# Weight pieces laid out by partition in a fused macaron block

## The diff under test

The host hands every weight over with each piece already in the order of the buffer: 128 partitions, each with its 4096 float32 numbers side by side (16 KB). A transfer of a piece therefore has 128 runs where it had 1024 of 2 KB (512 runs of 4 KB for Ws2). The values and the places on the chip stay the same for all pieces but Ws1, whose columns in a partition are now ordered by 128-column group first and then by chunk, so that the two matmuls that read it take their 128 columns from another place. Wq, Wk, Wv, Wo, W1, W2, Ws1 and Ws2 are concerned; x, the rows and the expert weights are not. The number, order, size and waits of the transfers are unchanged.

```diff
-def piece(w, r, c):
-    return w[1024 * r:1024 * r + 1024, 512 * c:512 * c + 512].rearrange("(c p) f -> p c f", p=128)
...
-        self.Wq_d = din("Wq", [D, D])
+        self.Wq_d = din("Wq", [2, 128, 4096])
...
-        self.Ws1_d = din("Ws1", [D, FE])
-        self.Ws2_d = din("Ws2", [FE, D])
+        self.Ws1_d = din("Ws1", [128, 4096])
+        self.Ws2_d = din("Ws2", [128, 4096])
...
+    def s1_tile(w, fc, dc):
+
+        return w[:, 1024 * fc + 128 * dc:1024 * fc + 128 * dc + 128]
...
-                m = te.matmul(K.bank(j % 2), K.ws1[:, dc, 128 * fc:128 * fc + 128], K.xnT1(dc, 512 * b, 512),
+                m = te.matmul(K.bank(j % 2), K.ws1(fc, dc), K.xnT1(dc, 512 * b, 512),
...
-    po.dma_start(K.ws1, K.Ws1_d.rearrange("(c p) f -> p c f", p=128)).then_inc(S.d_ws1, 16)
+    po.dma_start(K.VV[:, 16896:20992], K.Ws1_d).then_inc(S.d_ws1, 16)
     w.wait_ge(S.d_x[3], 16)
-    po.dma_start(K.ws2, K.Ws2_d.rearrange("(c p) f -> p c f", p=128)).then_inc(S.d_ws2, 16)
+    po.dma_start(K.VV[:, 20992:25088], K.Ws2_d).then_inc(S.d_ws2, 16)
     po.dma_start(K.sel[:, :], K.sel_d).then_inc(S.d_sel, 16)
     w.wait_ge(S.d_x[7], 16)
     for k in range(2):
-        po.dma_start(as8(K.slot(k)), piece(K.Wv_d, 0, k)).then_inc(S.d_wv, 16)
+        po.dma_start(K.slot(k), K.Wv_d[k]).then_inc(S.d_wv, 16)
...
         elif name[0] == "w1":
-            dst, src = as8(K.wcW1[name[1]]), piece(K.W1a_d, 0, name[1])
+            dst, src = K.wcW1[name[1]], K.W1a_d[name[1]]
...
+    def pieces(w):
+
+        a = w.reshape(-1, 8, 128, w.shape[1] // 512, 512)
+        return np.ascontiguousarray(a.transpose(0, 3, 2, 1, 4)).reshape(a.shape[0], a.shape[3], 128, 4096)
```

More of the change, by code:

```diff
@@ L152, in __init__ @@
         self.x0_d = din("x0", [T, D])
-        self.Wq_d = din("Wq", [D, D])
-        self.Wk_d = din("Wk", [D, D])
-        self.Wv_d = din("Wv", [D, D])
-        self.Wo_d = din("Wo", [D, D])
+        self.Wq_d = din("Wq", [2, 128, 4096])
+        self.Wk_d = din("Wk", [2, 128, 4096])
+        self.Wv_d = din("Wv", [2, 128, 4096])
+        self.Wo_d = din("Wo", [2, 128, 4096])
         self.cols_d = din("cols", [128, 56])
         self.ds_d = din("dsc0", [1, 1])
-        self.W1a_d = din("W1a", [D, FF])
-        self.W2a_d = din("W2a", [FF, D])
+        self.W1a_d = din("W1a", [8, 128, 4096])
+        self.W2a_d = din("W2a", [2, 4, 128, 4096])
         self.rows_d = din("rows", [6, D])
-        self.Ws1_d = din("Ws1", [D, FE])
-        self.Ws2_d = din("Ws2", [FE, D])
+        self.Ws1_d = din("Ws1", [128, 4096])
+        self.Ws2_d = din("Ws2", [128, 4096])
         self.W1e_d = din("W1e", [NE, D, FE])
@@ L231, in __init__ @@
         self.rp1 = r[:, 464:480]
-        self.ws1 = as8(self.VV[:, 16896:20992])
         self.ws2 = self.VV[:, 20992:25088].rearrange("p (c f) -> p c f", c=4)
@@ L255, in slot, with ws1 @@
         return self.RG[:, 4096 * (k % 4):4096 * (k % 4 + 1)]
+    @staticmethod
+    def s1_tile(w, fc, dc):
+        return w[:, 1024 * fc + 128 * dc:1024 * fc + 128 * dc + 128]
+    def ws1(self, fc, dc):
+        return self.s1_tile(self.VV[:, 16896:20992], fc, dc)
     def xnT1(self, dc, lo, n):
@@ L1310, in tensor_main @@
             c, nn = 512 * dc + 128 * lo, 128 * (hi - lo)
-            m = te.matmul(K.bank(P.bank_of[key])[:, 0:nn], as8(K.slot(kk))[:, dc, 128 * fc:128 * fc + 128],
+            m = te.matmul(K.bank(P.bank_of[key])[:, 0:nn], K.s1_tile(K.slot(kk), fc, dc),
                           K.xn3t(b)[:, c:c + nn], start=dc == 0, stop=dc == 7, skip_group_check=True)
@@ L2216, in pool_first @@
                 w.wait_ge(S.d_sp[i % 8], 32)
-            po.dma_start(as8(K.slot(2)), piece(K.Wk_d, 0, 0)).then_inc(S.d_wk0, 16)
+            po.dma_start(K.slot(2), K.Wk_d[0]).then_inc(S.d_wk0, 16)
         if k == ROW2 + 16:
@@ L2222, in pool_first @@
             w.wait_ge(S.turned2, 16)
-            po.dma_start(as8(K.slot(3)), piece(K.Wq_d, 0, 0)).then_inc(S.d_wq0, 16)
+            po.dma_start(K.slot(3), K.Wq_d[0]).then_inc(S.d_wq0, 16)
             for i in (12, 13):
@@ L2226, in pool_first @@
                 w.wait_ge(S.d_sp[i % 8], 32)
-            po.dma_start(as8(K.HT[:, :]), piece(K.Wk_d, 0, 1)).then_inc(S.d_wk1, 16)
+            po.dma_start(K.HT[:, :], K.Wk_d[1]).then_inc(S.d_wk1, 16)
 def pool_general(K, S, G, po, w, again):
@@ L2260, in pool_main @@
     w.wait_ge(S.v_mm, NV)
-    po.dma_start(as8(K.slot(4)), piece(K.Wq_d, 0, 1)).then_inc(S.d_wq1, 16)
+    po.dma_start(K.slot(4), K.Wq_d[1]).then_inc(S.d_wq1, 16)
     for i, name in enumerate(P.copies()):
         if name[0] == "wo":
-            dst, src = as8(K.wcWo[name[1]]), piece(K.Wo_d, 0, name[1])
+            dst, src = K.wcWo[name[1]], K.Wo_d[name[1]]
         elif name[0] == "w1":
-            dst, src = as8(K.wcW1[name[1]]), piece(K.W1a_d, 0, name[1])
+            dst, src = K.wcW1[name[1]], K.W1a_d[name[1]]
         elif name[0] == "w2":
-            dst, src = as8(K.wcW2[name[1], name[2]]), piece(K.W2a_d, name[2], name[1])
+            dst, src = K.wcW2[name[1], name[2]], K.W2a_d[name[1], name[2]]
         elif name[0] == "s1":
-            dst, src = as8(K.wcS1), K.Ws1_d.rearrange("(c p) f -> p c f", p=128)
+            dst, src = K.wcS1, K.Ws1_d
         else:
-            dst, src = K.wcS2.rearrange("p (c f) -> p c f", c=4), K.Ws2_d.rearrange("(c p) f -> p c f", p=128)
+            dst, src = K.wcS2, K.Ws2_d
         w.wait_ge(S.d_wc[i % 2], 16 * (i // 2))
@@ L2421 @@
                      r("L0_attn_ln2_g"), r("L0_attn_ln2_b")], axis=0)
+    def pieces(w):
+        a = w.reshape(-1, 8, 128, w.shape[1] // 512, 512)
+        return np.ascontiguousarray(a.transpose(0, 3, 2, 1, 4)).reshape(a.shape[0], a.shape[3], 128, 4096)
     cols = np.concatenate([r("L0_attn_" + k).reshape(-1, 128).T for k in ("bq", "bk", "b1", "bv")], axis=1)
     shared = {
-        "Wq": r("L0_attn_Wq"), "Wk": r("L0_attn_Wk"), "Wv": r("L0_attn_Wv"), "Wo": r("L0_attn_Wo"),
+        **{k: pieces(r("L0_attn_" + k))[0] for k in ("Wq", "Wk", "Wv", "Wo")},
         "cols": np.ascontiguousarray(cols),
         "dsc0": r("L0_attn_dist_scale").reshape(1, 1),
-        "W1a": r("L0_attn_W1"), "W2a": r("L0_attn_W2"),
+        "W1a": pieces(r("L0_attn_W1"))[0],
+        "W2a": np.ascontiguousarray(pieces(r("L0_attn_W2")).transpose(1, 0, 2, 3)),
         "rows": np.ascontiguousarray(rows),
-        "Ws1": r("L0_ffn_Ws1"), "Ws2": r("L0_ffn_Ws2"),
+        "Ws1": np.ascontiguousarray(r("L0_ffn_Ws1").reshape(8, 128, 4, 128).transpose(1, 2, 0, 3)).reshape(128, 4096),
+        "Ws2": np.ascontiguousarray(r("L0_ffn_Ws2").reshape(4, 128, 1024).transpose(1, 0, 2)).reshape(128, 4096),
         "W1e": r("L0_ffn_W1"), "W2e": r("L0_ffn_W2"),
```

## What the kernel has to compute

```python
x = x + 0.5 * ffn(layernorm(x))          # relu(x @ Ws1)**2 @ Ws2, plus experts weighted by
                                         # trunc(prob), which is 0 unless a probability is 1
x = x + attn(layernorm(x))               # q, k, v = x@Wq, x@Wk, x@Wv; 16 heads of 64; T = 2048
                                         # S = (q.k - dist_scale*|t-u|) / 8, key u masked for heads > u
                                         # x' = layernorm(tokens + softmax(S) v @ Wo + bo)
                                         # y = relu(x' @ W1 + b1) @ W2 + b2;  z = layernorm(y + x')
x = x + 0.5 * ffn(layernorm(x))          # the same Ws1, Ws2 again
```

## Where the time went without the edit

| what | value |
|---|---|
| median of 3 runs | 1264.4 us (1263.77 to 1274.86) |
| profiled execution, its own time | 1272.0 us |
| its span on the slowest core (core 3) | 1270.4 us |
| spans of the eight cores | 1249.6 to 1270.4 us |
| PE busy | 1163.3 us (92%) |
| DVE busy | 817.8 us (64%) |
| ACT busy | 722.9 us (57%) |
| DMA packets | 67767, 181.78 MB |

### Its profile

The page is one execution under the profiler, slowest core; times in us unless marked ns, Lnnn a source line. Parts: engine busy times, 40 slices in busy tenths (PEclk is TensorE's granted clock), DMA queues, the critical chain, the costliest instruction groups (busy, mean ns, idle before and its releaser), DMA issues.

```text
span 1270.4 us, 26954 instructions; the slowest of 8 cores (1249.6 to 1270.4 us)
## 1 busy us (share of the span) xinstructions
PE 1163.3 (92%) x10196; PEld 588.6 (46%) x10196; DVE 817.8 (64%) x1194; ACT 722.9 (57%) x758; POOL 28.4 (2%) x66
## 2 busy tenths in 40 slices
PE   1899779999997899999899999999999988999996
PEld 1445334444443564444355444446544433745454
DVE  5786515566565965658896555889656688725284
ACT  3664437766674676665487576458667643522332
POOL 1000010000000000000000000000000000000000
PEclk9999989999997999999999999999999998999998
DMA  9942469999999833222743233473223177945404
GB/s 207 244 163 84 100 101 120 111 111 162 137 134 194 187 109 103 98 95 94 244 130 131 79 105 109 130 231 118 105 72 133 67 220 269 333 157 199 166 18 152
DMA packets 67767, 181.78 MB, mean 143 GB/s; under 512 B 5150, under 2 KB 43044, under 8 KB 57512
## 3 DMA queue, kind: packets, MB, share of 16 engines
q1 hardware_dynamic: 39208, 150.47, 35.9%
q0 software_dynamic: 28416, 29.41, 20.2%
HBM read 178.86 MB, written 51.38 MB: 181 GB/s over the span
## 4 chain that ended last, share of the span: by engine, by line
PE 71%; DMA 10%; DVE 8%; issue 5%; ACT 4%; SPq 1%; DVEq 0%; ACTq 0%; POOL 0%; POOLq 0%
PE PS L1297 14%; PE PS L1281 14%; PE PS L1183 10%; PE PS L1225 9%; PE PS L1205 8%; PE PS L1261 4%; PE PS L1025 3%; DMA VV<-Ws 2%; DMA Y<-x1sp 2%; PE PS L1338 2%; DMA out<-KT 2%; PE PS L1058 2%; DVE EB L1597 2%; PE PS L1079 1%; DMA RG<-wcWo 1%
## 5 line engine op out<-in xcount | busy, mean ns | idle before, releaser
L1917 ACT ACTIVATE VV<-PS 128x2048 bf16<-128x2048 f32 x128 | 240.3, 1877 | 120.9 <-PE PS L1183 119.7
L1917 ACT ACTIVATE EB<-PS 128x2048 bf16<-128x2048 f32 x128 | 240.3, 1877 | 117.7 <-PE PS L1183 116.3
L1297 PE MATMUL PS<-RG,H 128*128 128x512 bf16 x1024 | 247.9, 380 | 0.0
L1281 PE MATMUL PS<-HT,RG 128*128 128x512 bf16 (+1 forms) x1216 | 234.7, 329 | 1.5 <-DVE H L1654 0.7
L1597 DVE TENSOR_TENSOR VV<-VV,DP 128x2048 bf16<-128x2048 bf16 x128 | 156.3, 1222 | 97.7 <-ACT VV L1917 97.2
L1597 DVE TENSOR_TENSOR EB<-EB,DP 128x2048 bf16<-128x2048 bf16 x128 | 156.2, 1220 | 43.8 <-ACT EB L1917 43.4
L1183 PE MATMUL PS<-QP,KT 64*128 64x512 bf16 x1024 | 157.1, 384 | 10.5 <-ACT VV L1917 5.0
L1281 PEld LDWEIGHTS PS<-HT,RG 128*128 128x128 bf16 x1216 | 105.5, 98 | 91.1 <-issue 38.6
L1297 PEld LDWEIGHTS PS<-RG,H 128*128 128x128 bf16 x1024 | 89.0, 98 | 114.9 <-issue 30.9
L1205 PEld LDWEIGHTS PS<-VV 128*128 128x128 bf16 x2048 | 79.5, 98 | 32.1 <-issue 9.8
L1205 PEld LDWEIGHTS PS<-VV,EB 128*128 128x128 bf16 x2048 | 77.7, 97 | 34.4 <-issue 13.9
(11 more groups left out here) (194 smaller groups left out, 1217.2 us busy)
## 6 DMA issues: line engine op xcount, KB each, us to landing
RG<-wcW SPq DMA_DIRECT2D x61, 1024.0 KB, 5.9
wcW<-W1a POOLq DMA_DIRECT2D x8, 1024.0 KB, 23.8
wcW<-W2a POOLq DMA_DIRECT2D x8, 1024.0 KB, 21.5
RG<-wcWo SPq DMA_DIRECT2D x6, 1024.0 KB, 11.6
Y<-x1sp SPq DMA_DIRECT2D x12, 512.0 KB, 8.7
XT<-x1sp SPq DMA_DIRECT2D x12, 512.0 KB, 6.5
KT<-zsp SPq DMA_DIRECT2D x12, 512.0 KB, 7.7
out<-KT SPq DMA_DIRECT2D x12, 512.0 KB, 3.4
```

The source lines that it names most:

```text
L1281: m = te.matmul(K.bank(P.bank_of[key])[:, 0:nn], as8(K.slot(kk))[:, dc, 128 * fc:128 * fc + 128], K.HT[:, 512 * dc + lo:512 * dc + lo + nn ...
L1297: m = te.matmul(K.bank(P.bank_of[key]), K.H1[:, 512 * g + 128 * tt:512 * g + 128 * tt + 128], as8(K.slot(kk))[:, g % 8, :], start=g == 0, ...
L1917: sc.activation(K.eb(k), K.PS[:, 0:2048], AF.Exp, bias=-12.0, scale=1.0).then_inc(S.exp, 1)
```

## Expected

After 60 us VectorE, then TensorE, was taken as the limit, so only the first stage's filling could shrink: 1264.4 - 6.4 (Ws1's wait) + about 2 (new waits for x) = 1260 us, 8 times in 10 between 1252 and 1268.

## Measured

Change in run time: +3.5%.

The changed kernel takes 1312.86 us (median of 4 runs) against 1264.96 us of the kernel before on the same chip: a ratio of 1.0354, 95% interval 1.0319 to 1.0389, or 47.9 us slower. One of the 4 runs fell into a slower state, in which the cores of one die have a lower clock and which the kernel before shows now and then too (1420.89 us): the ratios here leave such runs out, and the other three have a median of 1310.19 us, 45.2 us above the kernel before. The spans of the eight cores lie between 1292.1 and 1314.0 us, so all of them lose.

A forecast was written before the change was run, and what follows sets the result against it.

The forecast's parts named there:

- The copies during attention end no wait of TensorE that I count: Attention stage: the 20 weight copies to DRAM were taken to end no counted TensorE wait, so only the earlier filling could shrink.
- A packet is one run: All weight transfers: seven of eight runs of each piece were taken to go, and with them that share of packets.
- Ws1's wait of 6.4 us goes: First stage: TensorE's single wait for the first handed-over weights, 6.4 us for Ws1, would vanish.
- About 2 us of new waits for x: First stage: longer weight packets beside the 4 KB rows of x would add about 2 us of waits for x.
- the 4.4 us of the sum: Whole kernel: the net gain in 1264.4 - 6.4 + about 2 = 1260 us.
- 11.5 us of engine time given back by fewer packets: Four pieces of 1024 packets, 4096 x 0.045 / 16, would free 11.5 us of all engines; half was expected to show.
- The strongest way to the slower side: First stage: weights crowd out x tiles 8 to 15, VectorE's saturated stretch starts some 12 us later; 1270 us, no own chance.

## Afterwards

### Why the prediction was wrong

The prediction said 1260 us, within 1252 to 1268, and gave slower by over 1% a chance of 0.06. The changed kernel takes 1312.86 us.

**The main cause of the outcome.** The 20 weight copies from DRAM to DRAM, which fill the engines during attention, now move in packets of 32 KB written that last about 4.7 us, where they moved in packets of 1 KB. The same 16 engines serve SyncE's queue, and it gets only one to two packets in for each of these: 444 packets of 1 KB beside 352 of 32 KB from 190 to 300 us (1.2 to 1.3 to one on each of the eight cores), and 142 to 223 beside 91 to 97 from 335 to 365 us. A store of q is 128 packets of 1 KB, 8 for each engine, so behind packets of 4.7 us it would take 38 us (an estimate from these rows); the median of twelve such stores was 47.8 us, where it was 11.3 us before. The loads of wcWo (the copy of Wo) land after 103.7 us instead of 13.6, and TensorE stops for 35.8 us at once. With only the copies cut back to 1 KB packets, and the new layout and first stage kept, the kernel took 1266.33 us against 1269.6 us of the kernel before beside it (ratio 0.9966). With the new layout for Wo, W1 and W2 alone, which are only copied, and the old first stage, the loss was 2.6%.

The Trainium skill states the mechanism on its page "DMA: Bandwidth & Descriptors", section "Queues, rings and completion order": an engine goes round-robin between its queues, a packet at a time. By that rule, the trace agrees roughly: the turns of the two queues are near each other in number, 444 beside 352, and 740 packets of data beside 784 with 16 KB packets, while their bytes are not, 0.45 MB beside 12.19.

**Where the 47.9 us are.** The profiled executions differ by 43.6 us on their slowest cores (1270.4 and 1314.0 us). The matmuls that need wcWo first start at 344.1 us before and at 394.6 us after. The long wait is 35.8 of these 50.5 us. The other 14.7 us were lost earlier in small pieces: from 190 to 300 us alone TensorE is busy 102.66 us where it was 108.86 us, and it is back at 108.38 us with the copies in 1 KB packets. At the long wait the granted clock also fell to its lower level, 1.2 GHz: 0.50 from 365 to 395 us, 0.86 in the next 10 us. As the whole spans differ by less than these 50.5 us, nothing more is lost after that stage.

**Point by point:**

- *"The copies during attention end no wait of TensorE that I count", so only the first stage matters.* This is the step that failed. The waits of before show who waits now, not who shares engines. The trace of before had queue 0 at 90.4% of the engines from 190 to 300 us and SyncE's queue at 10.4% beside it; the prediction put the effect of longer packets there at nothing, because TensorE waited for none of the copies. What they cost was one wait of 35.8 us for loads on SyncE's queue. The prediction did ask that question of the first stage, and priced it at 2 us.
- *A packet is one run.* It was taken that a piece would go from 1024 packets to 128. That holds for transfers into the chip's memory (8,192-byte packets). From DRAM to DRAM both sides are contiguous over rows, and four rows became one packet. The size matters: with the copies in 8 KB packets on all engines the kernel took 1296.87 us, with 16 KB 1304.51 us. So even with unmerged rows the change would have lost about 2.3%.
- *Ws1's wait of 6.4 us goes.* Right: there is no such wait after, on any core. *About 2 us of new waits for x.* Right in kind, too small: VectorE's wait for x in the buffers VV rose from 10.6 to 15.5 us, slowest core each. By the median over the cores the first scores of attention start at 184.1 us instead of 186.2 us, while the cores of one kernel differ by 4 to 6 us. The kernel with the copies cut back to 1 KB packets gained 0.34%, between 0.04 and 0.65, which is 4.3 us beside the 4.4 us of the sum; but its own attention starts at 185.9 us, so where its gain arises isn't shown.
- *11.5 us of engine time given back by fewer packets.* The sum took 1024 packets for each of four pieces, but Ws2 had 512, so it should have been 3,584 packets and 10.1 us. In the first 70 us queue 0's share fell from 43.8% to 36.0%, which is 5.5 us of a full set of engines. It is not seen as time: Ws1 and Ws2 land in 14.7 us instead of 28.9 us, but the tiles of x in RG still need 27.7 us, and VectorE still waits for x.
- *The strongest way to the slower side, the weights crowding out x in the first stage, 1270 us.* Crowding by longer packets was the right mechanism in the wrong stage: it came where the copies run for 200 us.

Open: part of the early 14.7 us are gaps in which TensorE waited for nothing that the profile shows (9.3 us of them from 190 to 460 us, 2.0 us before). On core 6 four gaps of 1.8 to 2.6 us stand between 190 and 360 us, and each begins within 1.2 us after a packet of the instruction queue q8 does, of which there are 12; these packets last 1.5 us (median) where they lasted 0.9 us before. Instructions that come late through the same engines would fit; no run shows that this is the cause.

### What to carry to other kernels

A transfer can be made better by itself and worse for its neighbours: before giving a background copy longer runs, see which transfers share its engines at a DMA share near 1.0, and who waits for them. Two contiguous sides from DRAM to DRAM may merge beyond a row; an access pattern that cannot be merged keeps packets short, and an outermost count of 32 kept all engines in use where 4 and 2 did not. Short means short beside the other queue's needs: 8 KB on all engines still cost 2.35% here, and 1 KB nothing. Change the layout for the loads that are waited for and leave the copies in the background in short packets: with the copies in 1 KB packets the changed kernel took 0.9966 of the time of the one before.

### What the runs showed of the hardware that was not expected

- The length of the packets beside it sets what the other queue gets: with the engines full the hardware queue moved 3.15, 1.88, 0.85 and 0.45 MB in 110 us beside packets of 1, 8, 16 and 32 KB (part of it because its own loads were issued later).
- A packet lasts longer when more engines run copies: 0.62 us for 8 KB with queue 0 at 44.3% of the engines, 1.17 us at 93.1%; 1.23 us for 16 KB at 25.6%, 2.42 us at 97.5%.
- Long packets don't move the copies' bytes much faster at full engines: 10.65 MB from 190 to 300 us with 1 KB packets of before, 12.19 MB with 32 KB.
- An order of the same copy with an outermost count of 2 left queue 0 at 24.2% of the engines from 190 to 440 us, and made the kernel 37.5 us slower than a count of 32 did (1342.0 against 1304.51 us).
- A held-up queue holds up its issuer: one DMA issue of SyncE for a store of q took 36.58 us, where single ones took 0.32 to 1.20 us before.
